# Layer norm of a transformer's feed-forward layers: mean and 1/sqrt(var) spread over partitions by transposes of stride-zero columns

## What was changed

The norm's result is no longer made in token rows and turned back. The moments are still taken in token rows. The column of means, read with stride zero as 128 equal columns, is transposed to a tile in which every partition holds the means of the 128 tokens; the column of 1/sqrt(var) likewise. VectorE subtracts the first from the features-first activations that it already has (`xms`) and multiplies the difference by g and by the second. The norm's bias is left out of `xnf`: six products of W1's column groups with the bias vector (one column each) are added to b1 and serve as biases of the GELU and of the gating. The fillers `FILL_XMS`, `FILL_LN3` and `FILL_XNF` (2, 7 and 1 products in each layer) are gone.

```diff
--- before.py
+++ after.py
@@ -38,7 +38,7 @@
 FILL_FOLD = 2
 FILL_S = [0, 0, 2, 2]
 FILL_BACK, FILL_CTX, FILL_QF, FILL_LF, FILL_DD, FILL_CT, FILL_GN = 3, 5, 1, 4, 9, 1, 5
-FILL_XMS, FILL_LN3, FILL_XNF, FILL_UU, FILL_XS = 2, 7, 1, 1, 2
+FILL_UU, FILL_XS = 1, 2
 
 
 NH2, DH2 = 4, 32
@@ -146,6 +146,8 @@
         mv = sb("mv", [128, 2])
         ln_r = sb("ln_r", [128, 1])
         xn = sb("xn", [128, D])
+        xc3 = sb("xc3", [128, S])
+        cols3 = sb("cols3", [128, 6])
 
         w1 = sb("w1", [128, BLOCKS, W1_COLS])
         xf, x1 = sb("xf", [128, S]), sb("x1", [128, S])
@@ -484,21 +486,32 @@
                 weigh(l, 2)
                 weigh(l, 3)
 
-                keep_clock(FILL_XMS, 4)
+                def column_products(first, end):
+
+
+                    for c in range(first, end):
+                        at = W_G3 + (DI if c >= 3 else 0) + 128 * (c % 3)
+                        pe.matmul(ps[7][:, c:c + 1], w[:, at:at + 128], par3[:, l, Q_B:Q_B + 1], start=True, stop=True,
+                                  skip_group_check=True).then_inc(sem("cols3_ps"), 1)
+
+                column_products(0, 2)
                 pe.wait_ge(sem("xms_lo"), l + 1)
                 pe.wait_ge(sem("xms_hi"), l + 1)
                 pe.transpose(ps[X_BANK][:, 0:D], xms[:, :], ident).then_inc(sem("x_ps"), 1)
-                keep_clock(FILL_LN3, 4)
-                turn_norm(ln_layer(l))
+                column_products(2, 6)
+                pe.wait_ge(sem("ln_v_ready"), ln_layer(l) + 1)
+                pe.transpose(ps[5][:, 0:S], mv[:, 0:1].to_broadcast([128, 128]), ident).then_inc(sem("mean_ps"), 1)
 
                 last = l == LAYERS - 1
                 pe.wait_ge(sem("xmid_ready"), l + 1)
                 if last:
                     pe.matmul(ps[0][:, 0:D], xmid[:, :], ident, start=True, stop=False)
-                    pe.matmul(ps[0][:, 0:D], ones_row[:, :], rows[:, R_B2:R_B2 + D], start=False, stop=False)
                 else:
                     pe.matmul(ps[0][:, 0:S], ident, xmid[:, :], start=True, stop=False)
-                keep_clock(FILL_XNF, X_BANK)
+                pe.wait_ge(sem("ln_rstd"), ln_layer(l) + 1)
+                pe.transpose(ps[6][:, 0:S], ln_r[:, 0:1].to_broadcast([128, 128]), ident).then_inc(sem("r_ps"), 1)
+                if last:
+                    pe.matmul(ps[0][:, 0:D], ones_row[:, :], rows[:, R_B2:R_B2 + D], start=False, stop=False)
                 pe.wait_ge(sem("xnf_ready"), l + 1)
                 for half, banks in ((DI, (2, 3, 4)), (0, (6, 7, 5))):
                     for (o, m), b in zip(DI_CHUNKS, banks):
@@ -646,10 +659,11 @@
                 act.wait_ge(sem("av_ps"), QUADS * (l + 1))
                 act.activation(xms[0:64, :], ps[0][0:64, 0:S], ACT.Copy).then_inc(sem("xms_lo"), 1)
                 act.preload_act_table_set(GELU_SET)
+                act.wait_ge(sem("cols3_ready"), l + 1)
                 for c, ((o, m), b) in enumerate(zip(DI_CHUNKS, (2, 3, 4))):
                     act.wait_ge(sem("g3_ps"), 3 * l + c + 1)
                     act.activation(gl3[0:m, c, :], ps[b][0:m, 0:S], ACT.Gelu,
-                                   bias=par3[0:m, l, Q_BG + c:Q_BG + c + 1]).then_inc(sem("gl_sb"), 1)
+                                   bias=cols3[0:m, 3 + c:4 + c]).then_inc(sem("gl_sb"), 1)
                 if l < LAYERS - 1:
                     act.preload_act_table_set(EXP_SET)
                     act.wait_ge(sem("f3_ps"), l + 1)
@@ -665,12 +679,15 @@
         def _(dve):
             st = Steps(dve, sem("dve_step"))
 
-            def layer_norm(ln, src):
+            def moments(ln, src):
 
                 own = stats[LN_EPS[ln]]
                 st.mark(dve.bn_stats(own[:, 0:6], src))
                 st.settle()
                 dve.bn_aggr(mv[:, :], own[:, :]).then_inc(sem("ln_v_ready"), 1)
+
+            def layer_norm(ln, src):
+                moments(ln, src)
                 dve.wait_ge(sem("ln_rstd"), ln + 1)
                 dve.tensor_scalar(xn[:, :], src, mv[:, 0:1], ln_r[:, 0:1], ALU.subtract, ALU.mult)\
                     .then_inc(sem("xn_ready"), 1)
@@ -882,12 +899,20 @@
                 dve.wait_ge(sem("xms_lo"), l + 1)
                 dve.tensor_copy(xmid[:, :], ps[0][:, 0:S]).then_inc(sem("xmid_ready"), 1)
                 dve.wait_ge(sem("x_ps"), l + 1)
-                layer_norm(ln_layer(l), ps[X_BANK][:, 0:D])
-                turned_norm(ln_layer(l), xnf[:, :], p[:, Q_G:Q_G + 1], p[:, Q_B:Q_B + 1], sem("xnf_ready"))
+                moments(ln_layer(l), ps[X_BANK][:, 0:D])
+                dve.wait_ge(sem("cols3_ps"), 6 * (l + 1))
+                dve.tensor_tensor(cols3[:, :], ps[7][:, 0:6], p[:, Q_BA:Q_BA + 6], ALU.add).then_inc(sem("cols3_ready"), 1)
+                dve.wait_ge(sem("mean_ps"), l + 1)
+                st.mark(dve.tensor_tensor(xc3[:, :], xms[:, :], ps[5][:, 0:S], ALU.subtract))
+                dve.wait_ge(sem("r_ps"), l + 1)
+                st.settle()
+                dve.scalar_tensor_tensor(out=xnf[:, :], in0=xc3[:, :], scalar=p[:, Q_G:Q_G + 1], in1=ps[6][:, 0:S],
+                                         op0=ALU.mult, op1=ALU.mult).then_inc(sem("xnf_ready"), 1)
+                dve.wait_ge(sem("cols3_ready"), l + 1)
                 for c, ((o, m), b) in enumerate(zip(DI_CHUNKS, (6, 7, 5))):
                     dve.wait_ge(sem("a3_ps"), 3 * l + c + 1)
                     dve.wait_ge(sem("gl_sb"), 3 * l + c + 1)
-                    dve.scalar_tensor_tensor(out=uu3[0:m, c, :], in0=ps[b][0:m, 0:S], scalar=p[0:m, Q_BA + c:Q_BA + c + 1],
+                    dve.scalar_tensor_tensor(out=uu3[0:m, c, :], in0=ps[b][0:m, 0:S], scalar=cols3[0:m, c:c + 1],
                                              in1=gl3[0:m, c, :], op0=ALU.add, op1=ALU.mult).then_inc(sem("uu_ready"), 1)
                 dve.wait_ge(sem("f3_ps"), l + 1)
                 if l < LAYERS - 1:
```

## The computation

```python
def ffn_layer(x, g, bln, W1, b1, W2, b2):
    mu = x.mean(-1, keepdims=True)
    var = ((x - mu) ** 2).mean(-1, keepdims=True)
    xn = (x - mu) / jnp.sqrt(var + 1e-05) * g + bln
    hg = xn @ W1 + b1
    a, gate = jnp.split(hg, 2, -1)
    return a * jax.nn.gelu(gate, approximate=False) @ W2 + b2
for i in range(DEPTH):      # 6 layers; shift_tokens moves half of the features by one token
    x = attn_layer(shift_tokens(x), Wqkv[i], q_scale[i], k_scale[i], Wo[i]) + x
    x = ffn_layer(shift_tokens(x), ln_g[i], ln_b[i], W1[i], b1[i], W2[i], b2[i]) + x
```

## The kernel as it stood

| | before |
|---|---|
| median of 3 runs | 311.56 us (311.22 to 312.01) |
| profiled execution: its time | 311.06 us |
| profiled execution: span of the slowest core | 309.3 us |
| spans of the 8 cores | 308.0 to 309.3 us |
| granted TensorE clock, mean of each core | 0.994 to 1.000 |
| busy: TensorE, weight loads, VectorE, ScalarE, GpSimd | 86%, 56%, 55%, 58%, 35% |

### Its profile

The page is one execution under the profiler, slowest core; times in us unless marked ns, Lnnn a source line. Parts: engine busy times, 40 slices in busy tenths (PEclk is TensorE's granted clock), DMA queues, the critical chain, the costliest instruction groups (busy, mean ns, idle before and its releaser), DMA issues.

```text
span 309.3 us, 4751 instructions; the slowest of 8 cores (308.0 to 309.3 us)
## 1 busy us (share of the span) xinstructions
PE 267.5 (86%) x1673; PEld 172.6 (56%) x1673; DVE 169.9 (55%) x491; ACT 179.7 (58%) x455; POOL 109.5 (35%) x181
## 2 busy tenths in 40 slices
PE   2998887989889888897999799979987998899886
PEld 1564553666657644344754575466456645754574
DVE  2424434334343335697369737873885388449743
ACT  1334533467666631269556946794588558756862
POOL 1212313223222110395029404920591069008800
PEclk9999999999999999899999999999999999999999
DMA  6999980031343000000022004100500050000000
GB/s 132 297 323 266 311 313 6 2 115 37 123 152 122 2 0 1 0 2 0 1 89 120 1 2 142 64 2 1 205 4 1 0 207 3 2 1 0 0 3 8
DMA packets 4634, 23.66 MB, mean 77 GB/s; under 512 B 897, under 2 KB 1793, under 8 KB 3073
## 3 DMA queue, kind: packets, MB, share of 16 engines
q1 hardware_dynamic: 4610, 23.36, 23.2%
HBM read 23.29 MB, written 0.07 MB: 76 GB/s over the span
## 4 chain that ended last, share of the span: by engine, by line
PE 42%; POOL 21%; ACT 15%; DVE 12%; issue 8%; DMA 1%; SPq 0%; POOLq 0%; DVEq 0%; ACTq 0%
PE ps L244 9%; PE ps L449 6%; POOL inv L960 6%; POOL wf L981 5%; PE ps L305 3%; ACT cc L612 3%; ACT dd L612 3%; PE ps L275 2%; PE ps L310 2%; PE ps L413 2%; POOL wf L985 2%; PE ps L238 2%; POOL ln_r L912 2%; ACT L654 2%; POOL inv L970 2%
## 5 line engine op out<-in xcount | busy, mean ns | idle before, releaser
L244 PE MATMUL ps<-ident_h 128*128 128x512 bf16 x240 | 69.1, 399 | 2.4 <-ACT cc L612 2.2
L912 POOL TENSOR_TENSOR ln_r<-mv,minus_half 128x1 f32<-128x1 f32 x25 | 13.7, 548 | 122.8 <-DVE mv L673 122.8
L960 POOL TENSOR_TENSOR inv<-ss,minus_half 128x4 f32<-128x4 f32 x42 | 42.1, 1019 | 1.0
L244 PEld LDWEIGHTS ps<-ident_h 128*128 128x128 bf16 x240 | 22.0, 103 | 22.4 <-issue 4.1
L449 PE MATMUL ps<-pt,w 128*128 128x128 f32 x192 | 25.1, 279 | 0.0
L404 PE MATMUL ps<-wvo,xs 128*128 128x512 f32 x48 | 23.6, 593 | 0.0
L449 PEld LDWEIGHTS ps<-pt,w 128*128 128x128 f32 x192 | 23.2, 191 | 0.2
L825 DVE TENSOR_TENSOR wf<-ps,tabs 128x512 f32<-128x512 f32 x36 | 23.0, 681 | 0.0
L705 DVE TENSOR_TENSOR yy<-act,ps 128x128 f32<-128x128 f32 x16 | 4.6, 287 | 30.6 <-ACT act L550 21.1
L394 PE MATMUL ps<-w,xs 128*128 128x512 f32 x36 | 19.6, 627 | 2.0 <-DVE wf L814 2.0
L847 DVE TENSOR_REDUCE mx<-ps 128x2 f32<-128x256 f32 x48 | 18.0, 418 | 4.9 <-PE ps L435 4.1
(11 more groups left out here) (193 smaller groups left out, 577.0 us busy)
## 6 DMA issues: line engine op xcount, KB each, us to landing
w<-in_w_dram SPq DMA_DIRECT2D x6, 1557.0 KB, 9.1
wf<-in_wf_dram SPq DMA_DIRECT2D x6, 1024.0 KB, 5.6
w<-in_w_dram SPq DMA_DIRECT2D x7, 768.0 KB, 14.7
w<-in_w_dram SPq DMA_DIRECT2D x1, 576.0 KB, 7.0
qks<-in_qk_scale_dram SPq DMA_DIRECT2D x1, 384.0 KB, 22.1
cst<-in_consts_dram SPq DMA_DIRECT2D x1, 320.0 KB, 7.4
w<-in_w_dram SPq DMA_DIRECT2D x1, 192.0 KB, 4.5
tok<-in_x_dram SPq DMA_DIRECT2D x1, 64.0 KB, 1.7
```

The source lines that it names most:

```text
L244: pe.matmul(ps[bank][:, :].rearrange("p (h t) -> p h t", h=4), ident_h[:, :], ident_h[:, :].unsqueeze(1).to_broadcast([128, 4, 128]), star ...
L912: pool.tensor_tensor(ln_r[:, :], mv[:, 1:2], minus_half[:, :], ALU.pow).then_inc(sem("ln_rstd"), 1)
L960: pool.tensor_tensor(inv3[t][:, h], ss3[t][:, h], minus_half[:, :].to_broadcast([128, 4]), ALU.pow)\
```

## Forecast, written ahead of the run

The norm's serial chain was taken to bound the kernel: what leaves it leaves the end. About 3.0 us saved gave 308.5 us; 1.2 us back for clock falls gave 309.7 us, range 307.9 to 313.0.

## On the chip

Change in run time: +1.4%.

The kernel after took 316.08 us (median of 4 runs, 315.24 to 316.67) against 311.64 us before (also of 4 runs, 311.22 to 312.01): a ratio of 1.0141, 95% interval 1.0114 to 1.0167. Neither the shorter chain nor the work taken away shows in it. One run of all that follow, of the kernel before without its fillers, came in a slower state of the chip, in which the cores of one die show a lower clock (332.38 us), and is left out of the median and ratio given for that kernel. The two lines of the page of the kernel after that matter are the span and the granted clock in 40 slices.

A forecast was written before the change was run, and what follows sets the result against it.

The forecast's parts named there:

- The shorter chain: Norm of the six feed-forward layers: 0.44 us less after 1/sqrt(var) in each; with some tenths for fillers, about 3.0 us.
- The mean and the column products are hidden: In the norm: mean's transpose and subtraction end near 273.3, hidden; six column products replace fillers, needed only by the GELU.
- What one fall costs: Behind the norm: W1 products and the next layer's start at half speed, an estimated 1 to 1.5 us each time.
- The part about the start of the next layer: A clock fall also hits the start of the next layer at half speed, within the 1 to 1.5 us.
- How often it falls: TensorE's clock around the norm: a fall in about one of six layers on the slowest core, taking 1.2 us back.
- The stated way to the other side: The clock falls in most layers, four or five times 1.3 us, giving 314 us; slower was given 0.17.

## Looking back

### Why the prediction was wrong

It forecast 309.7 us (307.9 to 313.0), faster; the kernel became slower, 316.08 us against 311.64. The main cause of the measured outcome is TensorE's clock: the ten fillers of each layer that the change dropped (products of a bf16 identity with itself, 512 columns wide, whose result nobody reads) had held it at full speed, and without them it fell to half behind the norm in 38 of 48 cases (8 cores, 6 layers) of the profiled execution, and in all six layers on the slowest core. On the slowest core each fall made the stretch of the products with W1 and W2 1.46 us longer (2.66 to 4.12). Two runs show it from both sides: with only the fillers taken out of the kernel before, and its old norm kept, the time went from 310.79 to 319.95 us; the changed kernel with four fillers put back took 308.06 us against the same 310.79, with no fall left in the layers.

- **The shorter chain: right.** The forecast was 0.44 us for each layer and 3.0 us in all (six times 0.44 is 2.64, where the sum has 2.7). From the end of GpSimd's power to the end of the normalised tile it became 0.52 us shorter (1.28 to 0.76): a transpose of 0.32 and a VectorE step of 0.35 in place of steps of 0.41, 0.33 and 0.41. Some 0.06 us of it goes again behind it, where the stretch of the products takes 2.66 us instead of 2.60: the first GELU starts 0.59 us after the first product with W1 instead of 0.53, and no run shows why. The last layer gains 0.80 (2.17 to 1.37) less 0.17 (2.50 to 2.67, with the column products 128 columns wide, where the clock held in that layer). That is 5 x 0.45 + 0.63 = 2.9 us, and the changed kernel with its clock held took 307.95 to 308.06 us against 310.79, 2.7 to 2.8 less.
- **The mean and the column products are hidden: right for the chain.** Both are done before the last VectorE step can start. Moving the column products out of the norm, with eight fillers in it, gave 308.02 us, the same as leaving them (308.06).
- **What one fall costs: right, at the upper end.** The forecast was 1 to 1.5 us, with 1.2 in the sum; it is 1.46. The part about the start of the next layer, which was to run at half speed too, does not hold: from the end of the products to the next norm it took 24.31 to 24.43 us with a fall and 24.34 to 24.44 without.
- **How often it falls: this step failed.** One fall in six layers on the slowest core was assumed, from a single case before, where the clock fell in the cross attention after a stretch of thin work. It was six in six. The sum of the slowest core is 6 x 1.46 = 8.8 us lost against 2.9 gained, +5.9; its span went from 309.0 to 314.4 us. (It also came to the first norm 0.25 us earlier, and the way from the products to the next norm was on average 0.06 us shorter than before.) With the forecast's own terms, 308.5 us and 1.3 us for each of six falls, the time is 316.3. The stated way to the other side, four or five falls and 314 us, had the mechanism and was given too small a chance.

The error was to treat the falls as independent events at chance positions. In the trace after, all eight cores had a fall, and seven of them had one in each layer behind their first (cores 0, 1 and 4 from layer 3 on, core 5 from layer 2, cores 3, 6 and 7 from layer 1); only core 2 had two, then two layers at full speed, then one. A layer with a fall is mostly 30.75 us from norm to norm (30.49 to 30.84), one without 29.33, so a fall also changes where the next norm comes. That this is what makes the falls repeat is argued, not shown; no run here changed it alone. One distance is not needed for it: in the kernel before without its fillers the norms behind a fall lay 30.89 to 32.14 us apart, and a fall came in each. Nor need the slowest of 8 cores be typical: the cores of that execution had from three to six falls, and the metric takes the worst. In all four timed executions of the changed kernel the slowest core was at a clock of 0.967, and no core was above 0.989. A maximum over cores should have been priced.

The same norm, with TensorE busy for 2.45 and 2.47 of 3.10 us, kept the clock once and lost it the next time on one core, so the busy time of that stretch alone does not tell whether it will fall. Between the kernels it does go with the outcome: in the 3.10 us ahead of the products with W1 of layers 1 to 5, TensorE was busy for 0.85 to 1.21 us in the kernel before without its fillers (47 of 48 fell), 2.45 in the changed kernel (38 of 48), and 2.60 with its column products 128 columns wide instead of one, 2.80 in the kernel before and 3.09 with four fillers put back (none). The Trainium skill, "TensorE: Matmul & The Clock Gate", section "What's actually happening", says that the array's clock is gated by how busy TensorE has been lately, with only two states, full and half. The trace agrees on the states: 1.00 on one side and 0.50 inside the falls, 2.4 and 1.2 GHz. With those wide column products, at the same number of instructions, the kernel took 307.95 us (310.79 before, same chip) and had no fall. The six one-column products that took the fillers' place were thus not enough in that place, and six wide ones were; whether the columns streamed or the 0.15 us more of busy time did it is not shown.

### What to carry to other kernels

Before products that nobody reads are removed from a wait, ask what they do for the clock, and price their removal by the number of places and by the worst core: here ten fillers of each layer were worth 9.2 us when they alone were taken out, three times what the shorter chain gave. Work put in their place should be wide, not merely many instructions: if narrow products stand in a gap anyway, streaming them 128 columns wide cost nothing here and was worth 7.3 us. A change that shortens a chain and empties TensorE at once should be tried with the gap filled, since the two effects have opposite signs (-2.8 and +7.3 us here).

### What the runs showed of the hardware that was not expected

- A product of one column and one of 128 columns, both with new fp32 weights, cost nearly the same time in a row: the eight entries of the weight loads took 1.00 us either way, and the products 0.95 and 1.06 us. For the clock they were not the same: 38 falls in 48 cases with the narrow ones, none with the wide.
- Falls come in series on a core: 38 of 48 cases, on seven of eight cores without a break once they had begun in the layers.
- A stride-zero column as the operand of a transpose costs nothing extra: 0.30 and 0.32 us, against 0.33 for the transpose of a full tile.
